# First attention of a fused attention and feed-forward kernel: place of the fourth group's shift on TensorE, and one GpSimd product for both parts of the keys

### What does this kernel compute?

```python
def _L0_xattn_ref(value, key, query, mask, w_out, b_out):   # x: (64,128,128), ctx: (64,77,128)
    H, D = 16, 8
    q = query.reshape(N, Q, H, D)      # the layer-normalised x
    k = key.reshape(N, K, H, D)        # ctx
    v = value.reshape(N, K, H, D)      # ctx
    energy = jnp.einsum('nqhd,nkhd->nhqk', q, k)
    energy = jnp.where(mask == 0, -1e22, energy)
    attn = jax.nn.softmax(energy / sqrt(128), axis=-1)
    out = jnp.einsum('nhqk,nkhd->nqhd', attn, v).reshape(N, Q, H * D)
    return out @ w_out.T + b_out
x = x + _L0_xattn_ref(ctx, ctx, _layernorm(x), mask, w_out, b_out)
```

### Which lines change?

On TensorE the shift of the fourth group is put ahead of the second half of the weighing instead of behind it. The high and low keys become two halves of one tile, and GpSimd makes the keys by head of both parts in one product, after the low keys are there, where it made two, the first of them as soon as the high keys were there. The waits that count these products are halved to match.

```diff
-        k_hi = core.sb("a0_k_hi", [P, S], F32R)
-        k_lo = core.sb("a0_k_lo", [P, S], F32R)
-        kb_hi = core.sb("a0_k_by_head_hi", [P, 2, W], F32R)
-        kb_lo = core.sb("a0_k_by_head_lo", [P, 2, W], F32R)
+        k_parts = core.sb("a_k_parts", [P, 2, S], F32R)
+        kb = core.sb("a_k_by_head", [P, 2, 2, W], F32R)
...
                 wait(pool, masked, 4 * (t - 1))
-                pool.wait_ge(k_hi_ready, t + 1)
-                nc.gpsimd.tensor_tensor(kb_hi[:, p, :].rearrange("p (i s) -> p i s", i=4), k_hi[:, :].bitcast(F32).unsqueeze(1).to_broadcast([P, 4, S]),
-                                        heads[:, :, :], ALU.mult).then_inc(kb_ready, 1)
                 pool.wait_ge(k_lo_ready, t + 1)
-                nc.gpsimd.tensor_tensor(kb_lo[:, p, :].rearrange("p (i s) -> p i s", i=4), k_lo[:, :].bitcast(F32).unsqueeze(1).to_broadcast([P, 4, S]),
-                                        heads[:, :, :], ALU.mult).then_inc(kb_ready, 1)
+                wide = [P, 2, 4, S]
+                nc.gpsimd.tensor_tensor(kb[:, p, :, :].rearrange("p e (i s) -> p e i s", i=4), k_parts[:, :, :].bitcast(F32).unsqueeze(2).to_broadcast(wide),
+                                        heads[:, :, :].unsqueeze(1).to_broadcast(wide), ALU.mult).then_inc(kb_ready, 1)
...
-                wait(dve, kb_ready, 2 * t)
-                nc.vector.tensor_tensor(k_lo[:, :], TURN[:, P:P + S], k_hi[:, :].bitcast(F32), ALU.subtract).then_inc(k_lo_ready, 1)
+                wait(dve, kb_ready, t)
+                nc.vector.tensor_tensor(k_parts[:, 1, :], TURN[:, P:P + S], k_parts[:, 0, :].bitcast(F32), ALU.subtract).then_inc(k_lo_ready, 1)
...
-                wait(act, kb_ready, 2 * t)
-                nc.scalar.copy(k_hi[:, :], TURN[:, P:P + S]).then_inc(k_hi_ready, 1)
+                wait(act, kb_ready, t)
+                nc.scalar.copy(k_parts[:, 0, :], TURN[:, P:P + S]).then_inc(k_hi_ready, 1)
...
-                pe.wait_ge(kb_ready, 2 * n + 2)
-                for q, kb, first in ((q_hi, kb_hi, True), (q_hi, kb_lo, False), (q_lo, kb_hi, False)):
+                pe.wait_ge(kb_ready, n + 1)
+                for q, part, first in ((q_hi, 0, True), (q_hi, 1, False), (q_lo, 0, False)):
                     for g in range(4):
                         d = slice(32 * g, 32 * g + 32)
-                        pe.matmul(SCORES[g][:, 0:W], q[d, p, :], kb[d, p, :], start=first, stop=False)
+                        pe.matmul(SCORES[g][:, 0:W], q[d, p, :], kb[d, p, part, :], start=first, stop=False)
...
                 if last is not None:
                     turn_probs(last, 2, 1 - k % 2)
+                if n is not None:
+                    shift(n, 3)
                 if late is not None:
                     weigh(late, 1, (k + 2) % 4)
-                if n is not None:
-                    shift(n, 3)
                 if last is not None:
                     turn_probs(last, 3, 1 - k % 2)
```

### What does the profiler show before the change?

One profiled execution on the slowest core, in us unless ns is written; L12 is line 12 of the kernel. 1 busy time (PEld: TensorE's weight loads), 2 busy tenths in 40 slices (PEclk: granted clock), 3 DMA queues, 4 the chain that ended last, 5 costly groups with the idle time before them and its releaser, 6 DMA issues. The chain is left out here.

```text
span 2402.0 us, 64642 instructions
## 1 busy us (share of the span) xinstructions
PE 2181.4 (91%) x20325; PEld 1804.9 (75%) x20325; DVE 1753.8 (73%) x4323; ACT 1543.4 (64%) x4428; POOL 787.4 (33%) x877
## 2 busy tenths in 40 slices
PE   4999998999979999999999999999999999687707
PEld 2666667788858888888888888888888888565407
DVE  6888887788756666666666667666667666487896
ACT  3777775333237777777777777777777777446955
POOL 4999990000013333333333333333333333330000
PEclk9999995899989999999999999999999999899958
DMA  4321110000000000000000000000000000000004
GB/s 121 87 60 46 46 36 1 1 0 0 0 3 7 5 4 5 5 5 5 4 5 5 5 5 4 5 5 5 5 5 4 5 5 5 3 0 0 0 0 140
DMA packets 83850, 39.36 MB, mean 16 GB/s; under 512 B 16035, under 2 KB 83494, under 8 KB 83798
## 3 DMA queue, kind: packets, MB, share of 16 engines
q1 hardware_dynamic: 83504, 38.66, 5.9%
q10 hardware_dynamic: 294, 0.07, 0.0%
HBM read 30.31 MB, written 8.39 MB: 16 GB/s over the span
## 5 line engine op out<-in xcount | busy, mean ns | idle before, releaser
L1310 POOL TENSOR_TENSOR a_probs<-a_probs,a_rden 128x410 f32<-128x410 f32 x512 | 445.4, 870 | 928.6 <-DVE a_rden L1333 928.6
L1434 ACT ACTIVATE a_probs<-bank,a_negmax 128x205 f32<-128x205 f32 x1024 | 436.9, 437 | 50.2 <-DVE a_negmax L1327 47.1
L1327 DVE TENSOR_REDUCE a_negmax<-bank 128x2 f32<-128x410 f32 x512 | 274.3, 576 | 150.5 <-PE bank L1518 150.4
L1442 ACT COPY a_turned_probs<-bank 128x512 f32<-128x512 f32 x256 | 150.0, 586 | 276.1 <-PE bank L1527 275.9
L1543 PE MATMUL bank<-a_turned_probs,a_v 128*64 128x128 f32 (+1 forms) x4096 | 281.6, 278 | 1.6 <-DVE a_turned_probs L1339 0.8
L1527 PE MATMUL bank<-ident,a_probs 128*128 128x128 f32 (+1 forms) x2048 | 280.2, 280 | 0.0
L1543 PEld LDWEIGHTS bank<-a_turned_probs,a_v 128*64 128x64 f32 (+1 forms) x4096 | 219.8, 136 | 66.8 <-issue 50.0
L1527 PEld LDWEIGHTS bank<-ident,a_probs 128*128 128x128 f32 (+1 forms) x2048 | 221.1, 144 | 27.3 <-issue 0.3
L1434 ACT ACTIVATION_READ_ACCUMULATOR a_probs<-bank,a_negmax 128x1 f32 x1024 | 211.9, 207 | 0.0
L1333 DVE RECIPROCAL a_rden<-a_den 128x2 f32<-128x2 f32 x512 | 84.3, 165 | 150.0 <-ACT a_probs L1434 141.4
L1374 DVE TENSOR_TENSOR a_k_lo<-bank,a_k_hi 128x412 fp32r<-128x412 f32 x256 | 149.6, 584 | 53.6 <-ACT a_k_hi L1467 53.6
(11 more groups left out here) (311 smaller groups left out, 5668.3 us busy)
## 6 DMA issues: line engine op xcount, KB each, us to landing
a_ctx<-in_ctx SPq DMA_DIRECT2D x128, 38.5 KB
a_ctx_by_row<-in_ctx SPq DMA_DIRECT2D x128, 38.5 KB
x<-in_x SPq DMA_DIRECT2D x8, 512.0 KB, 7.4
x_parked<-x SPq DMA_DIRECT2D x64, 64.0 KB, 1.6
x<-x_parked SPq DMA_DIRECT2D x16, 256.0 KB, 2.9
out_x<-x SPq DMA_DIRECT2D x16, 256.0 KB, 2.4
a_mask<-in_mask SPq DMA_DIRECT2D x16, 154.0 KB, 2.5
a_ctx_by_row<-in_ctx SPq DMA_DIRECT2D x64, 26.0 KB
```

What stands on the lines that cost most here:

```text
L1310: nc.gpsimd.tensor_tensor(probs[:, s % 4, :, :], probs[:, s % 4, :, :], rden[:, 2 * s:2 * s + 2].unsqueeze(2).to_broadcast([P, 2, J]), ALU ...
L1327: nc.vector.tensor_reduce(negmax[:, 2 * d:2 * d + 2, e], two(SCORES[d % 2][e])[:, :, 0:J], AX.X, ALU.max, negate=True).then_inc(max_done, 1)
L1434: x = nc.scalar.activation(probs[:, s % 4, e, :], two(SCORES[s // 2 % 2][e])[:, s % 2, 0:J], ACT.Exp, bias=negmax[:, s, e:e + 1], accum_ou ...
L1442: nc.scalar.copy(turnedP[:, s % 4, :, :, :], TURNED[s % 4][:, :].rearrange("p (k h t) -> p k h t", k=2, h=2)).then_inc(kept_by_act, 1)
```

### How fast was the old version?

| | |
|---|---|
| median of three runs | 2402.21 us |
| profiled execution, its own time | 2403.8 us |
| its span | 2402.0 us |
| TensorE matmul busy | 2181.4 us (91%) |
| VectorE busy | 1753.8 us (73%) |
| ScalarE busy | 1543.4 us (64%) |
| GpSimd busy | 787.4 us (33%) |
| first attention, 200 to 250 us: TensorE, VectorE, ScalarE, GpSimd busy | 47.17, 44.35, 36.73, 45.50 us |
| TensorE clock granted there | 1.00 |

### What was expected?

The prediction took the first attention to be bound by the handover between batches' scores: up to 0.34 us a step from the order, mostly taken back by merging, leaving 64 x 0.07 = 4.5 us of 2402; forecast 2398 us, range 2387 to 2408.

### Did it help?

Change in run time: -0.22%.

The changed kernel takes 2397.31 us (median of 12 runs, 2395.91 to 2399.0) against 2402.9 us (12 runs, 2398.81 to 2407.07) for the kernel before: a ratio of 0.9978, 95% interval 0.997 to 0.9985, or 5.6 us less. The profiled execution took 2397.26 us, its span is 2395.5 us.

The account below looks back on a forecast made before the run.

Parts of the forecast that it names:

- What bounds it is the handover from one batch's scores to the next: First attention, 64 steps: TensorE idles 0.34 us before the scores, awaiting the fourth exponential; the order change gains up to that.
- The merged product takes most of that back: First attention: GpSimd's single product, 1.21 us, starts after the low keys; scores start near 203.68 us instead of 203.75.
- the forecast's own way to the slower side: First attention: keys with two broadcast dimensions take 1.4 us, scores start 0.12 us later, 2410 us; slower by over 0.3%: 0.17.
- The other stages are untouched: All stages outside the first attention: no change in time was forecast for them.

### Why was the prediction right in the total and wrong in its parts?

The forecast was 2398 us, no more than 4.5 us of gain, most likely within 0.3%; measured were 2397.31 us and a ratio of 0.9978, 5.6 us of gain. The number is right, in part by luck. The main cause of the measured gain is not the one that was forecast: about 4 of the 5.6 us come from the last feed-forward layer. There VectorE takes the low part of the layer's input (the split) while GpSimd multiplies by the row scale; the two start mostly within 0.1 us of each other, and the split takes 0.68 us if VectorE is first and up to 1.56 if GpSimd is. Behind the first split, the kernel before lost that race in five steps of its profiled execution, the changed kernel in one. One wait that keeps the two apart took 4.5 us from the kernel before (2403.27 to 2398.76) and left the changed kernel where it was (2397.31 and 2397.06). With that wait in both, the change is worth 1.7 us. This agrees with the Trainium skill, SBUF — State Buffer, section "Who interferes with whom": a VectorE instruction with two SBUF inputs and a GpSimd instruction that reads SBUF share an interface, and issue order decides which of them blocks. The rows agree on the order: with VectorE first the two take 0.68 and 1.55 us, with GpSimd first 1.55 and 1.04.

What makes the race fall well in the changed kernel was not tried and stays open. Its layer begins 1.4 us earlier; the clock granted to TensorE, low at the layer's beginning, is 0.89 from 2085 to 2100 us in its trace and 0.78 in that of the kernel before, so it rose earlier. That its 12 runs lie within 3.1 us and those of the kernel before within 8.3 (4.1 in ten runs with the wait) fits a race that goes differently from run to run, but only one profile of each was read.

Step by step:

- "What bounds it is the handover from one batch's scores to the next", so that removing the fourth exponential's wait would be worth up to 0.34 us a step. This is the step that failed. The exponential did come earlier, but the order change alone shortened the step by 0.017 us (5.193 to 5.176) and the time by 1.8. The pace was set by another ring, which holds no scores: first turning of probabilities, ScalarE's copies, high queries, low keys, VectorE's sum and reciprocal, GpSimd's scaling, next turning, 5.13 us. With the order change alone TensorE did not idle ahead of the scores any more, but its weight loads idled 0.31 us ahead of the turning. The rows that would have warned were in the trace of before:

```profile
203.86 2.39 POOL L491 TENSOR_TENSOR a_probs<-a_probs,a_rden 128x616 f32<-128x616 f32 x2 [0.54 <-DVE a_rden L544]
...
205.20 0.71 PEld L682 LDWEIGHTS bank<-ident,a_probs 128*103 128x103 f32 x6
205.31 0.82 PE L682 MATMUL bank<-ident,a_probs 128*103 128x128 f32 x6
```

The first of these two scalings takes 1.21 us and ends at 205.07, and the turning starts 0.13 us behind it, the same 0.13 us as with the order change alone (204.39 to 204.52). So this ring was already closed before the change, and earlier scores could shorten only the little that TensorE's order added to it.

- "The merged product takes most of that back": right in kind. The scores of the changed kernel wait 0.39 us for it, and its turning starts 0.21 us behind the end of the scaling (204.17 to 204.38), so there the ring through low keys, merged product and scores sets the pace. The size was off: 1.387 us where 1.21 was taken from the scaling of as many elements, close to the 1.4 us of the forecast's own way to the slower side. Merging cost about 5 us.
- The changed kernel did not end slower because of a term that was missing from the sum. With one product the waits count to t and n + 1 instead of 2 t and 2 n + 2. That removes a register instruction that VectorE ran after the high queries had arrived; the low keys (the low part of the keys, made by VectorE) now start 0.09 us behind them in three steps of four, where it was 0.20 us (0.11 us less), and 0.19 us in the fourth, where it was 0.21. With the doubled counts put back and the extra wait kept, the changed kernel took 2402.04 us, 5.0 more than with the simple ones. So inside the first attention the order gives 1.8 us, merging costs 5.1, and the simpler counts give 5.0: 1.7 us remain. The 5.1 and the 5.0 compare kernels of two sessions and are good to about 1 us. The Trainium skill, Perfetto Trace Analysis, section "Sequencer-only Instruction (DRAIN, etc)", says that the sequencer takes up the next instruction only when such an instruction has waited and run; the 0.11 us are in line with that. The instruction is also gone from ScalarE's stream, where the high keys come no earlier (0.74 and 0.75 us behind the start of the copies). With the two products kept, a count for each took the kernel with the order change from 2396.95 to 2391.96 us, and VectorE's gap explains this by itself: three steps of four lost 0.10 us and the fourth 0.02, 0.08 on average. With one product two more gaps changed: GpSimd's product starts 0.07 us sooner behind the low keys and TensorE's scores 0.09 us later behind the product, and 0.064 us a step is what was saved.
- "The other stages are untouched": true of the code, wrong of the time. The miss of this term (about 4 us more gain) and the too large gain of the first attention (4.5 against 1.7) nearly cancelled, and that is the luck in the total.

### What carries over to other kernels?

Before pricing the removal of a wait, follow each engine's next wait in the same step: a pipeline that is tuned has several closed rings of nearly the same length, and the gain is at most the difference to the longest ring that stays. A wait's value that must be computed in a loop can cost time on the critical path when another wait stands in front of it (here 0.11 us a step on VectorE); a count for each event took it away. And a difference of a few microseconds may sit in a stage that nobody changed: compare the traces stage by stage before crediting the diff.

### What did the runs show of the hardware?

- A VectorE split (128x512, both inputs in SBUF) and a GpSimd multiply of the same size nearly queue: they take 0.68 and 1.04 us apart from each other, and when they overlap, the later one ends 1.57 to 1.59 us after the first has started. So it takes 1.55 us if it starts 0.03 us later and 1.48 if it starts 0.09 us later.
- A GpSimd product of 128x616 elements takes 1.387 us with two repeated operands and an fp32r output, and 1.225 us as the in-place scaling; two of 128x308 take 0.777 each. Merging saved 0.17 us of GpSimd's time in each step and cost about 5 us of the kernel's: with two products the last one ended 1.29 us after the low keys were begun (202.03 to 203.32), as the high half had run while they were made, and the merged one ends 1.70 us after (201.12 to 202.82).
- One register instruction between two waits of VectorE delayed the instruction behind it by 0.11 us, in three steps of four; the step fell by 0.08 us with two products and by 0.064 with one when it was gone.
